# SiLU mixture in two token halves, and a small attention spread over its neighbours, in a four-layer decoder

### What is the reference?

```python
x = x + L1_xattn(layernorm(x), ctx)          # 16 heads, softmax over 512 context rows
x = x + L1_ffn(layernorm(x))
x = x + L2_attn(layernorm(x))
x = x + L2_xattn(layernorm(x), ctx)          # 16 heads, softmax over 512 context rows
...
def L1_ffn(x):                               # 8 experts + 1 shared, hidden 256
    scores = softmax(x @ Wr); topk_w, topk_idx = top_k(scores, 2); topk_w /= topk_w.sum() + 1e-20
    g = silu(einsum('th,ehd->etd', x, Wg)); u = einsum('th,ehd->etd', x, Wu)
    out_all = einsum('etd,edh->eth', g * u, Wd)
    return (gathered out_all * topk_w).sum + silu(x @ Sg) * (x @ Su) @ Sd
def L2_attn(x):                              # attends over the batch index: s = 4, causal
    qkv = (einsum('sbe,fe->sbf', x, in_proj_weight) + in_proj_bias) * gamma
    attn = softmax(where(causal, q @ k.T / sqrt(8), -inf))     # 16 heads of 8, per token
    return ((attn @ v * linear_alpha) @ out_proj_weight.T + out_proj_bias) * linear_gamma
```

### Which lines change?

The mixture runs in 18 units (nine experts for batches 0 and 1, then nine for batches 2 and 3), in single PSUM banks; the up projections of the first three units and the first routing are issued inside the last ten slots of X1. A unit has three windows, in which other work is put: the FP4 steps of the weights and the second routing in the first half; in the second half L2a of batches 0 and 1, and slots 0 to 4 of X2. L2a of batches 2 and 3 goes into slots 6 to 31 of X2. The bias of L2a's input projection is added on VectorE instead of by a matmul, with gamma multiplied into the weights and the bias beforehand on GpSimd. The queue of SyncE has X2's query loads and maxima interleaved. The numbering of norms and hidden units follows; the FP4 steps are the same operations, cut into ten calls.

```diff
-front = [(st, b) for st in ORDER for b in range(B)]
+L2_ORDER = [("L2a", 0), ("L2a", 1), ("L2x", 0), ("L2x", 1), ("L2a", 2), ("L2x", 2), ("L2a", 3), ("L2x", 3)]
+front = [(st, b) for st in ORDER[:6] for b in range(B)] + L2_ORDER
...
+EARLY_X2 = 5
+TAIL1 = 86
+L1F_UNITS = 2 * (NE + 1)
+SWIGLU_FIRST = [(u, j) for u in range(3) for j in range(F1J)]
+SWIGLU_BEFORE = {88: 1, 89: 1, 90: 1, 91: 1, 92: 1, 93: 1}
...
 TensorE
+    SWIGLU_BANKS = [("h0", "h1"), ("e1", "v")]
+        def swiglu_up(u, j):
+            e = u % (NE + 1)
+            n = F1J * u + j
+            if n == 0:
+                claim("s0")
+                pe.wait_ge(d_w1, 16)
+            g = u // (NE + 1)
+            for part, name in enumerate(SWIGLU_BANKS[j]):
+                claim(name)
+                at = ((part * 9 + e) * F1J + j) * P
+                pe.matmul(bank[name], ffn_w[:, at:at + P], xnT[:, g * 512:(g + 1) * 512],
+                          start=True, stop=True).then_inc(up_ps, 1)
+                free[name] = (silu_done, n + 1) if part == 0 else (hidden, HID0["L1f"] + n + 1)
+        def swiglu_down(u):
+            ...
+            claim("e0")
+            pe.wait_ge(hidden, HID0["L1f"] + F1J * (u + 1))
+            hid = hid_unit("L1f", u)
+            for i in range(4):
+                for j in range(F1J):
+                    at = (18 * F1J + e * F1J + j) * P
+                    m = pe.matmul(ps_e[0][:, i * P:(i + 1) * P], hid[:, j, i * P:(i + 1) * P], ffn_w[:, at:at + P],
+                                  start=(j == 0), stop=(j == F1J - 1))
+        def swiglu_tail():
+            done = 0
+            for t in range(TAIL1, LAST[X1]):
+                if t == TAIL1:
+                    route("L1f", kp("L1f_router"), 0, (0, 1))
+                for u, j in SWIGLU_FIRST[done:done + SWIGLU_BEFORE.get(t, 0)]:
+                    swiglu_up(u, j)
+                done += SWIGLU_BEFORE.get(t, 0)
+                cross_slot(X1, t, kp("L1x_oT"), "L1f", window_tile)
+        def swiglu_ffn():
+            swiglu_tail()
+            for u in range(L1F_UNITS):
+                ahead = 0 < u < L1F_UNITS - 2
+                if ahead:
+                    swiglu_up(u + 2, 0)
+                swiglu_window(3 * u)
+                if ahead:
+                    swiglu_up(u + 2, 1)
+                swiglu_window(3 * u + 1)
+                swiglu_down(u)
+                swiglu_window(3 * u + 2)
+        def swiglu_window(v):
+            if v == 0:
+                route("L1f", kp("L1f_router"), 1, (2, 3), "s1")
+            if v in (19, 21, 23):
+                turn_f4_weights((v - 19) // 2)
+            w = v - L1F_UNITS // 2 * 3
+            if w in (1, 2):
+                turn_norm("L2a", w - 1)
+            if w in (3, 5):
+                l2_project((w - 3) // 2, window_tile)
+            if w in (11, 13):
+                turn_close("L2a", (w - 11) // 2)
+            if w in (12, 14):
+                project_out("L2a", (w - 12) // 2, kp("L2a_outT"), window_tile)
+            if w in (15, 17):
+                turn_norm(X2, (w - 15) // 2)
+            if w >= 27 - EARLY_X2:
+                cross_slot(X2, w - 27 + EARLY_X2, kp("L2x_T"), None, window_tile)
+        def l2_project(b, tile):
+            i = tile()
+            pe.wait_ge(norm_T, TURN_AT["L2a", b])
+            for j, t in enumerate(tiles(b)):
+                m = pe.matmul(ps_s[i][:, j, 0:3 * E], xnT[:, t * P:(t + 1) * P], kp("L2a_inT"), start=True, stop=True)
+        def l2_slot(t):
+            for b, at in ((2, t - 6), (3, t - 20)):
+                if at == 0:
+                    turn_norm("L2a", b)
+                if at == 1:
+                    l2_project(b, ring)
+                if at == 9:
+                    turn_close("L2a", b)
+                if at == 10:
+                    project_out("L2a", b, kp("L2a_outT"), ring)
+                if at == 12:
+                    turn_norm(X2, b)
...
-                    pe.matmul(ps, ones, rw("L2a_bin")[0:1, :], start=True, stop=False)
...
+        for t in range(EARLY_X2, TAIL0):
             if t < LAST[X2]:
                 cross_slot(X2, t, kp("L2x_T"), None)
+            l2_slot(t)
             chain(t)
...
 VectorE
+        def swiglu_window(v):
+            if v == 1:
+                route_first("L1f", 1, slice(4, 8), ps_s[1][:, 0, :])
+            if v == 3:
+                route_rest("L1f", 1e-20, 1, slice(4, 8))
+            if v == 5:
+                f4_first(f2_raw, "w")
+            if 8 <= v < 18:
+                f4_step(f2_raw, "w", v - 8, 0, f4_w)
+            ...
+            w = v - L1F_UNITS // 2 * 3
+            if w in (3, 5):
+                l2_take((w - 3) // 2, 1)
+            if w in (4, 6):
+                l2_weights((w - 4) // 2)
+            if w in (8, 10):
+                l2_values((w - 8) // 2)
+            if w in (9, 11):
+                l2_close((w - 9) // 2)
+            if w in (12, 14):
+                l2_add((w - 12) // 2, 1)
+            if w in (13, 15):
+                normalised(X2, (w - 13) // 2)
+            if w >= 27 - EARLY_X2:
+                cross_slot(X2, w - 27 + EARLY_X2, "L2f", window_tile)
+        def l2_slot(t):
+            for b, at in ((2, t - 6), (3, t - 20)):
+                if b == 3 and at == -2:
+                    statistics("L2a", b)
+                if b == 3 and at == -1:
+                    normalised("L2a", b)
+                if at == 1:
+                    l2_take(b, ring())
+                if at == 3:
+                    l2_weights(b)
+                if at == 6:
+                    l2_values(b)
+                if at == 8:
+                    l2_close(b)
+                if at == 10:
+                    l2_add(b, ring())
+                if at == 11:
+                    normalised(X2, b)
...
 SyncE
-        for b in range(B):
-            cross_inputs(X2, b)
+        cross_inputs(X2, 0)
+        cross_inputs(X2, 1)
         max_rows(X2, 0)
+        cross_inputs(X2, 2)
         max_rows(X2, 1)
+        cross_inputs(X2, 3)
```

More of the change, by code:

```diff
@@ L688, in cross_slot, with route @@
                 if at == 3:
-                    project_out(use, b, w_out)
+                    project_out(use, b, w_out, tile)
                 if at == 6 and following:
                     turn_norm(following, b)
-        def route(st, router, g=0, batches=range(B)):
-            claim("e0")
+        def route(st, router, g=0, batches=range(B), name="e0"):
+            claim(name)
+            ps = ps_s[1][:, 0, :] if name == "s1" else bank[name]
             for b in batches:
@@ L718, in gated_bias, with down @@
             free["e0"] = (bias_x, count)
-        def down(st, e, b, blocks, w2):
+        def down(st, e, b, w2):
             n = down_at(st, e, b)
@@ L723, in down @@
             claim(name)
[L724 to L730, removed]
+            u = b // 2 * EXPERTS[st] + e
+            pe.wait_ge(HIDS[st], HID0[st] + FJ * (u + 1))
+            hid, t0 = hid_unit(st, u), b % 2 * TPB
             for i in range(TPB):
-                for j in range(blocks):
+                for j in range(FJ):
                     m = pe.matmul(bank[name][:, i * P:(i + 1) * P], hid[:, j, (t0 + i) * P:(t0 + i + 1) * P], w2(e, j),
-                                  start=(j == 0), stop=(j == blocks - 1))
+                                  start=(j == 0), stop=(j == FJ - 1))
             m.then_inc(down_ps, 1)
@@ L764, in l0_mixture @@
                         l1_early(4 * e + 2 * k)
-                    down("L0f", e, 2 * g + k, FJ, lambda e, j: w2_of("L0f", e, j))
+                    down("L0f", e, 2 * g + k, lambda e, j: w2_of("L0f", e, j))
                     if g == 1:
@@ L786, in l3_piece @@
             else:
-                down("L3f", e, 2 * g + k, FJ, lambda e, j: w2_of("L3f", e, j))
+                down("L3f", e, 2 * g + k, lambda e, j: w2_of("L3f", e, j))
         def l3_tail():
@@ L802, in l3_tail @@
                 l3_piece(1, i)
-        def swiglu_ffn():
[L805 to L825, removed]
-                for b in range(B):
[L827 to L838, removed]
@@ L1147, in tensor_program @@
         l1_attention()
-        for t in range(EARLY_X1, LAST[X1]):
+        for t in range(EARLY_X1, TAIL1):
             cross_slot(X1, t, kp("L1x_oT"), "L1f")
         swiglu_ffn()
-        l2_attention()
-        for t in range(TAIL0):
+        for t in range(EARLY_X2, TAIL0):
             if t < LAST[X2]:
                 cross_slot(X2, t, kp("L2x_T"), None)
+            l2_slot(t)
             chain(t)
@@ L1320, in l3_tail, with swiglu_up @@
                 l3_piece(1, i)
-        def swiglu_ffn():
[L1323 to L1333, removed]
+        def swiglu_up(u, j):
+            n = F1J * u + j
+            if u >= 3 and j == 0:
+                g0, e0 = divmod(u - 3, NE + 1)
+                act.wait_ge(down_ps, down_at("L1f", e0, 2 * g0))
+            act.wait_ge(up_ps, UP0["L1f"] + 2 * n + 1)
```

(157 more changed lines are left out.)

274 lines of the change are left out of this document (100 added, 174 removed).

### What does the profiler show before the change?

How to read it: one execution, slowest core, us unless ns; L and a number is a source line. 1 busy time by engine, 2 the same in 40 slices (tenths; PEclk the granted TensorE clock), 3 DMA queues, 4 the chain that set the end, 5 groups by cost and what they waited for, 6 DMA issues and landing times.

```text
span 1404.8 us, 18616 instructions
## 1 busy us (share of the span) xinstructions
PE 1045.8 (74%) x7022; PEld 556.4 (40%) x7041; DVE 841.5 (60%) x2015; ACT 602.7 (43%) x978; POOL 231.2 (16%) x297
## 2 busy tenths in 40 slices
PE   3473669998999846667768977998249666667999
PEld 2231213333776623435323334563113232245757
DVE  6683867722225578887768546442888785664522
ACT  1142436664235357686437741110007445533332
POOL 2541300000001246745310000001210000010100
PEclk8577769998999966777769988995558777869999
DMA  5563140000000202430150031000112000000000
GB/s 142 169 227 108 45 158 2 2 2 1 1 1 23 69 30 69 132 117 1 51 198 5 2 89 38 0 1 0 41 50 92 2 0 2 31 1 0 1 8 8
DMA packets 47681, 67.44 MB, mean 48 GB/s; under 512 B 4903, under 2 KB 41976, under 8 KB 45896
## 3 DMA queue, kind: packets, MB, share of 16 engines
q1 hardware_dynamic: 46872, 65.19, 14.3%
q10 hardware_dynamic: 720, 1.05, 0.3%
HBM read 46.83 MB, written 19.01 MB: 47 GB/s over the span
## 4 chain that ended last, share of the span: by engine, by line
PE 49%; DVE 32%; issue 5%; DMA 5%; ACT 4%; SPq 3%; POOL 1%; DVEq 0%; ACTq 0%; POOLq 0%
PE ps_e L733 10%; PE ps_s L743 7%; DVE mx L1596 5%; PE ps_v L572 5%; PE ps_e L518 5%; PE ps_s L814 4%; DMA q_scr<-parts 3%; DVE ps_s L1592 3%; PE ps_s L537 3%; PE ps_e L516 2%; ACT work L1188 2%; DVE work L2033 2%; DVE work L1935 2%; DVE xn L1552 2%; DVE work L2035 2%
## 5 line engine op out<-in xcount | busy, mean ns | idle before, releaser
L1188 ACT ACTIVATE work<-ps_e 128x512 f32<-128x512 f32 x448 | 250.8, 597 | 190.1 <-PE ps_e L518 184.7
L518 PE MATMUL ps_e<-q_stack,ctx_stack 52*128 52x256 bf16 x768 | 152.0, 298 | 40.5 <-ACT work L1188 21.4
L1596 DVE TENSOR_REDUCE mx<-ps_s 128x2 f32<-128x1024 f32 x128 | 153.2, 1221 | 37.6 <-PE ps_s L537 35.8
L2278 POOL TENSOR_TENSOR rstd<-rstd,halves 128x2 f32<-128x2 f32 x52 | 37.3, 717 | 835.4 <-DVE rstd L1539 835.0
L733 PEld LDWEIGHTS ps_e<-ffn_w,work 128*128 128x128 f32 x1248 | 155.8, 198 | 31.8 <-issue 27.6
L733 PE MATMUL ps_e<-ffn_w,work 128*128 128x128 f32 x1248 | 158.4, 282 | 3.2 <-DVE x L1787 2.4
L537 PE MATMUL ps_s<-ctx_stack,q_stack 49*128 49x512 bf16 x384 | 133.2, 470 | 36.9 <-DVE mx L1596 24.3
L1281 ACT ACTIVATE work<-ps_s,keep 128x512 f32<-128x512 f32 x136 | 93.1, 687 | 143.6 <-PE ps_s L743 140.5
L572 PE MATMUL ps_v<-work,vaug 128*32 128x256 f32 x1536 | 132.8, 423 | 8.1 <-ACT work L1176 8.1
L1797 DVE SCALAR_TENSOR_TENSOR x<-ps_e,gates,x 128x128 f32<-128x128 f32 x192 | 57.7, 346 | 123.4 <-PE ps_e L733 120.2
L743 PE MATMUL ps_s<-xnT,ffn_w 128*128 128x512 f32 x240 | 119.5, 626 | 8.3 <-ACT work L1281 8.3
(11 more groups left out here) (349 smaller groups left out, 1703.4 us busy)
## 6 DMA issues: line engine op xcount, KB each, us to landing
q_stack<-q_scr SPq DMA_DIRECT2D x40, 192.0 KB
ctx_stack<-c_scr SPq DMA_DIRECT2D x4, 1536.0 KB
ffn_w<-in_L0f_w SPq DMA_DIRECT2D x1, 4608.0 KB, 14.8
q_scr<-parts SPq DMA_DIRECT2D x20, 192.0 KB, 2.1
ffn_w<-in_L1f_w SPq DMA_DIRECT2D x1, 3456.0 KB, 14.5
self_stack<-k_scr SPq DMA_DIRECT2D x16, 192.0 KB
ctx_stack<-kx_scr SPq DMA_DIRECT2D x2, 1536.0 KB
ffn_w<-in_L3f_w SPq DMA_DIRECT2D x1, 3072.0 KB, 9.9
```

The costliest lines, as they stand in the source:

```text
L518: m = pe.matmul(bank[name][:, half * S:(half + 1) * S], stack[p0:p0 + K_EXP, pair, b * nk + k * P:b * nk + (k + 1) * P], q_stack[p0:p0 + K ...
L1188: act.activation(pt[:, parity, :, :].rearrange("p k q -> p (k q)"), bank[f"e{parity}"], ACT.Exp).then_inc(exped, 1)
L1596: m = dve.tensor_reduce(mx[:, b, :, pair, part], ps_s[i][:], AX, ALU.max, negate=True)
```

### How long did it take before?

| what | value |
|---|---|
| median of three runs | 1414.1 us (1412.63 to 1419.75) |
| the profiled execution's own time | 1406.19 us |
| its span in the profile | 1404.8 us, mean granted TensorE clock 0.821 |
| TensorE matmul busy | 1045.8 us (74%) |
| VectorE busy | 841.5 us (60%) |
| ScalarE busy | 602.7 us (43%) |
| GpSimd busy | 231.2 us (16%) |
| chain that ended last, by engine | PE 49%, DVE 32%, issue 5%, DMA 5%, ACT 4% |

### Faster or slower?

The kernel now needs 3.5% less time.

The changed kernel takes 1366.4 us (median of four executions, 1359.62 to 1366.79) against 1413.4 us (1409.81 to 1419.75): a ratio of 0.9652, 95% interval 0.9606 to 0.9698, 47 us less. Its profiled execution has a span of 1365.2 us and a mean granted clock of 0.817, against 0.821.

A forecast was written before the change was run, and what follows sets the result against it. The prediction took TensorE to bound the SiLU mixture and VectorE the third cross attention's slots. Slot 5 was to come 87 us sooner, batches 2 and 3 to give back 22: net 65, 1414 - 65 = 1349 us, range 1327 to 1374.

The forecast's parts named there:

- The mixture is bound by TensorE: SiLU mixture: half an expert costs 5.22 us; 18 x 1.78 + 15 x 3.44 = 84 us remain after the early up projections.
- The first three units' up projections fill idle time: End of the second cross attention: 10 us of up projections fill idle time, delaying it by 2 us, to about 831 us.
- Coupling stalls of 15 us: Rest of the mixture: 15 us added for stalls because VectorE carries nearly as much work as TensorE.
- 84 + 13 + 15 = 112: Mixture's rest: 84 us projections, 13 for second routing, FP4 transposes, linear attention batches 0 and 1, five early slots; 15 stalls.
- Step 5's maximum at 944 us instead of 1031: Third cross attention: slot 5 begins near 944 us, where before it began at about 1031, 87 us gained.
- Batches 2 and 3 give back 22 us: Slots 6 to 31 of the third cross attention: linear attention batches 2 and 3 add 22 us on already bounding VectorE.
- The strongest way to the other side: Mixture's 54 windows each wait some 1.7 us more for round trips, eating 90 us, about 1425 us; chance of slower 0.04.

### Why was the prediction right, and where it was too high?

The forecast was 1349 us, the time is 1366.4 us: faster, as said, and inside the range of 1327 to 1374, but 47 us gained where 65 were summed. The main cause of the gain is that the linear attention, a chain of short VectorE operations with round trips during which TensorE was nearly idle, now runs beside other work. Slot 0's first maximum came 70.0 us after the mixture's last add before the change and 3.2 us after it in a version of the changed kernel with no slots of the third cross attention inside the mixture; 23 us of this come back in the later slots. Counted in that version (1359.5 us, 53 us gained): putting batches 2 and 3 back in front of the slots costs 18.4 us, putting batches 0 and 1 behind the mixture a further 16.3, and what is left is 18.3 us under the kernel before. Of that, removing the bias matmuls alone gives 14.7 us, when made on the kernel before. The remainder of 3.6 us understates the mixture in halves: its last add comes about 20 us sooner, but the attention cut into steps is 16 us slower when it runs alone (68.2 us against 52.0). Counted against the old, tighter attention, the 53 us would be about 18 for the overlap, 20 for the mixture in halves and 15 for the projection. This split is a sum of medians and traces; no run had the mixture in halves with the tight attention behind it.

- *The mixture is bound by TensorE, 5.22 us for half an expert, so 84 us for what is left after the first three units' up projections.* Right in the second half: with no attention among them, units 11 to 15 took 5.22 us each, and with batches 0 and 1 inside, the seven units up to the fifteenth took 43.0 us, 6.1 each, TensorE busy 42.1 of them.
- *The first three units' up projections fill idle time at the end of the second cross attention and delay it by 2 us.* This is the step that failed, by what it left out. The last norm was turned 48.4 us after the last row maximum, 37.2 us before the change: 11.2 us later, not 2. The six projections are the smaller part. In the version without early slots, with them moved behind the norm, it was still turned at 42.5 us, TensorE idle for 10.2 us of these, and with them inside at 44.3 and at full clock: 1.8 us for the projections. The 5.3 us in front of that come with the first routing, which the change puts into the same slots and the sum has at nothing there. Its chain of small VectorE operations, 5.4 us from first to last, stands in program order ahead of the reciprocal for the last output, which started 3.4 us late. That this chain is the cause rests on one trace, as no run left the routing outside. The last 4.1 us (48.4 against 44.3) are the same instructions in another execution, in which the granted clock was 0.57 for the 12 us from 822 to 834 us.
- *Coupling stalls of 15 us in the rest of the mixture.* Nearly right: from the norm to step 5's row maximum took 117.5 us where 84 + 13 + 15 = 112 were summed. But the stalls are not where I put them. Leaving out 8.7 us of FP4 steps shortened the first half by 3.3 us only; the first two units lose 6 us (16.6 us in place of 10.4) around the second routing, again a chain of small VectorE operations, and the first FP4 block. The largest one is the end: slot 0 waits 3 us for batch 0's query rows, 2.7 us of writing them out and 5.5 us of loading them after GpSimd's split, and the last two units' down projections stand behind slots that wait for VectorE, so that five slots take 15.7 us. Without early slots they take 5.7, though slot 0 then comes 4.8 us later after the norm.
- *Step 5's maximum at 944 us instead of 1031.* It came at 960.8. The 17 us are 4 us that this execution was already late before the change begins, about 8 of the second item (the sum rounds up by 1 there) and about 4.5 of the third.
- *Batches 2 and 3 give back 22 us, all on the path.* Right: slots 5 to 32 grew from 38.8 to 62.2 us, 23.4 us, for 20.4 us more VectorE busy time.
- *The strongest way to the other side: a round trip in each of the 54 windows, and the clock at half.* It did not come: the clock was 0.97 to 1.00 from 846.7 to 941.7 us, and the mixture's units took 5.3 to 6.6 us each in it after the first two. The figure given for this rival does not add up either: 90 us beyond the 15 and on top of 1349 would be about 1440, not 1425.

In the profiles the span fell by 39.6 us only, though step 63 comes 47.0 us sooner on the clock of the trace. The rest of the kernel, which the change does not touch, took 255.0 us against 247.6, with granted clocks of 0.85 and 0.88; the profiled execution of before (1406.2 us) was a quick one of its kernel (median 1413.4). The medians are what counts.

### What carries over to other kernels?

When a latency chain of small vector operations is spread over a neighbour, count two sums: its busy time comes back in full if the host stage is bound by the same engine (here 20.4 us of work cost 23.4 us), and only its round trips are hidden; beside a stage bound by another engine most of both is (here the mixture grew by 4.5 us, and taking the work out of it cost 16.3). When filling idle time of one engine, look at what the insert puts on the other engines: six projections on TensorE cost 1.8 us, a 5.4 us chain of small operations on VectorE ahead of the critical one came with 5.3. Work that waits for a DMA must not stand in program order ahead of work that could run.

### What did the runs show of the hardware?

TensorE's clock fell where it had hardly been idle. In the changed kernel it was busy 25.86 of 27.1 us at full clock (2.4 GHz), and then the clock was 0.57 for 12 us, near the lower level (1.2 GHz), with TensorE busy 11.30 us of them:

```profile
794.90:822.00 27.10, 25.86 (x263) 8.88 (x263) 6.19 (x24) 23.31 (x48) 0.70 (x1) 1.00 0.01 2
822.00:834.00 12.00, 11.30 (x58) 5.16 (x58) 5.28 (x27) 3.64 (x7) 0.00 (x0) 0.57 0.56 132
```

The run without early slots has the same instructions there and kept 1.00 throughout, which took 47.7 us to the first add in place of 51.8. With batches 2 and 3 of the linear attention moved ahead of the slots the norm came at 44.4 us, with all of that attention moved and with most FP4 steps left out at 48.4, though none of these edits touches what stands before it. The Trainium skill, "TensorE: Matmul & The Clock Gate", Part 1, says that the number of matmuls at the lower clock varies from run to run for one kernel. These traces agree, and show such a difference in the middle of a kernel: 0.57 against 1.00 for the same instructions. What sets it here was not tried.
